# Attention energies as pairs of 64-partition products, softmax by half and batch

**Trace summary.** The page is one execution under the profiler, slowest core; times in us unless marked ns, Lnnn a source line. Parts: engine busy times, 40 slices in busy tenths (PEclk is TensorE's granted clock), DMA queues, the critical chain, the costliest instruction groups (busy, mean ns, idle before and its releaser), DMA issues.

```text
span 47.8 us, 1137 instructions; the slowest of 8 cores (47.0 to 47.8 us)
## 1 busy us (share of the span) xinstructions
PE 42.8 (90%) x317; PEld 37.7 (79%) x317; DVE 27.2 (57%) x88; ACT 26.1 (55%) x76; POOL 22.9 (48%) x33
## 2 busy tenths in 40 slices
PE   0997999999969999979999999999999999999800
PEld 1995999898654556759999999999978889999600
DVE  0400839897876786986739997989835006030120
ACT  0092226499999949699997998999050000000000
POOL 2600040136755294090889999999999400000000
PEclk9999999999999999999999999999999999999999
DMA  0079721895889999989710000000000000422003
GB/s 0 4 214 297 155 99 19 254 111 132 235 274 305 343 325 291 339 305 329 315 69 0 14 0 0 0 7 0 0 0 0 0 0 0 150 83 87 23 3 107
DMA packets 3030, 5.84 MB, mean 122 GB/s; under 512 B 336, under 2 KB 1872, under 8 KB 3024
## 3 DMA queue, kind: packets, MB, share of 16 engines
q1 hardware_dynamic: 2592, 5.38, 37.0%
q10 hardware_dynamic: 432, 0.39, 3.6%
HBM read 5.24 MB, written 0.52 MB: 121 GB/s over the span
## 4 chain that ended last, share of the span: by engine, by line
PE 72%; ACT 9%; DMA 7%; issue 3%; DVE 2%; ACTq 0%; DVEq 0%
PE bank L808 8%; PE bank L820 8%; PE bank L813 8%; PE bank L683 8%; PE bank L685 8%; PE bank L684 8%; DMA qk_sb<-qk 7%; ACT prob L355 7%; PE bank L751 5%; PE bank L842 4%; PE bank L736 4%; PE bank L760 2%; PE bank L778 2%; PE bank L851 2%; PE bank L715 2%
## 5 line engine op out<-in xcount | busy, mean ns | idle before, releaser
L683 PE MATMUL bank<-b_hi,hgt_hi 128*128 128x256 f32 (+1 forms) x24 | 7.6, 316 | 0.0
L685 PE MATMUL bank<-b_hi,hgt_lo 128*128 128x256 f32 (+1 forms) x24 | 7.6, 316 | 0.0
L684 PE MATMUL bank<-b_lo,hgt_hi 128*128 128x256 f32 (+1 forms) x24 | 7.6, 316 | 0.0
L296 POOL TENSOR_TENSOR b_lo<-b_raw,b_hi 128x512 fp32r<-128x512 f32 x6 | 7.6, 1288 | 0.0
L842 PE MATMUL bank<-const-bfloat16-1.0 128*128 128x128 bf16 x57 | 5.8, 278 | 1.1 <-PEq L32 1.1
L842 PEld LDWEIGHTS bank<-const-bfloat16-1.0 128*128 128x128 bf16 x57 | 5.3, 129 | 1.2 <-issue 1.1
L355 ACT ACTIVATE prob<-bank,minus_max 128x128 f32<-128x128 f32 x16 | 5.4, 424 | 1.0 <-DVE minus_max L490 1.0
L614 DVE TENSOR_TENSOR result<-bank,signed_x 128x256 f32<-128x256 f32 x4 | 1.6, 422 | 7.6 <-PE bank L685 7.6
L292 POOL TENSOR_TENSOR a_lo<-a_raw,a_hi 128x512 fp32r<-128x512 f32 x4 | 5.0, 1290 | 0.0
L808 PE MATMUL bank<-xft_hi,a_hi 128*128 128x256 f32 x32 | 4.5, 283 | 0.4 <-ACT xft_hi L391 0.4
L683 PEld LDWEIGHTS bank<-b_hi,hgt_hi 128*128 128x128 f32 x24 | 4.5, 188 | 0.4
(11 more groups left out here) (92 smaller groups left out, 84.7 us busy)
## 6 DMA issues: line engine op xcount, KB each, us to landing
b_raw<-b SPq DMA_DIRECT2D x4, 512.0 KB, 11.8
a_raw<-a SPq DMA_DIRECT2D x3, 512.0 KB, 9.4
a_raw<-a SPq DMA_DIRECT2D x2, 256.0 KB, 4.2
out<-result SPq DMA_DIRECT2D x4, 128.0 KB, 1.8
x_sb<-x ACTq DMA_DIRECT2D x2, 128.0 KB, 4.4
x_sb<-x SPq DMA_DIRECT2D x2, 128.0 KB, 4.2
vs_sb<-vs SPq DMA_DIRECT2D x1, 129.0 KB, 5.0
qk_sb<-qk SPq DMA_DIRECT2D x1, 128.0 KB, 3.4
```

Of the source, the lines that this page charges most:

```text
L296: nc.gpsimd.tensor_tensor(b_lo[:, j], b_raw[:, j], b_hi[:, j].bitcast(F32), ALU.subtract).then_inc(b_lo_made, 1)
L683: nc.tensor.matmul(dst, hi_l, hi_r, start=start, stop=False)
L684: nc.tensor.matmul(dst, hi_l, lo_r, start=False, stop=False)
L685: return nc.tensor.matmul(dst, lo_l, hi_r, start=False, stop=stop)
```

**Old kernel.**

| what | before |
|---|---|
| median time | 49.58 us |
| profiled execution: its own time | 49.63 us |
| its span, slowest core | 47.8 us |
| TensorE matmul busy | 42.8 us (90%) |
| VectorE busy | 27.2 us (57%) |
| ScalarE busy | 26.1 us (55%) |
| GpSimd busy | 22.9 us (48%) |
| spans of the eight cores | 47.0 to 47.8 us |

**Computes.**

```python
# x: (32, 64, 512), ctx: (32, 64, 128)
def xattn(up, down, Wq, Wk, Wv, Wskip):                 # up = layernorm(x), down = ctx
    q = einsum('oc,bcn->bon', Wq, up)
    k = einsum('oc,bcm->bom', Wk, down)
    v = einsum('oc,bcm->bom', Wv, down)
    energy = einsum('bcn,bcm->bnm', q, k) / sqrt(64)
    attention = softmax(energy, axis=-1)                # over the 128 columns m
    return einsum('oc,bcn->bon', Wskip, up) + einsum('bnm,bcm->bcn', attention, v)
x = x + tanh(g_xattn[0]) * xattn(layernorm(x), ctx, ...)
# then scores = xf @ Wr.T, top 16 of 64 experts, their softmax as gates,
# h = xf @ A (rank 16), out = (h * gates) @ B, scaled by 2
x = x + tanh(g_ffn[0]) * ffn(layernorm(x), A, B, Wr)
```

**Change tried.**

`g_bd` with its zeroes is replaced by a compact `gk` of half the columns, filled by one copy per tile in place of two. The energies of a half (two chunks) are now eight products of 64 partitions by 128 columns, alternating between the upper and the lower batch and between two banks. The unit of softmax work becomes (half, batch) in place of (chunk): its maxima, exponentials, reciprocals and divisions cover two chunks of one batch. One filler block of 14 products becomes 7. The two tanh activations move from after `copy_v` to ahead of the first exponentials, the skip product (0, 1) to after the energies of tile 1, the skip product (1, 1) between the two turns of tile 0, and one VectorE `add_eps` to before the first maximum.

```diff
--- before.py
+++ after.py
@@ -86,7 +86,7 @@
     minus_half = sb("minus_half", [P, 1])
     rstd = per_tile("rstd", [P, 1])
     xn = per_tile("xn", [P, N + 1])
-    g_bd = sb("g_bd", [P, TILES, 2, M])
+    gk = sb("gk", [P, TILES, M])
     ones = nc.const_aps.tensor(1.0, (P, P), BF16)
     v = sb("v", [P, TILES, P])
     minus_max = per_tile("minus_max", [P, CHUNKS, 2])
@@ -126,7 +126,8 @@
 
     bank = [stack.enter_context(nc.psum_tensor(f"bank{n}", [P, 512], F32)) for n in range(8)]
 
-    ps_e = [[bank[0], bank[1], bank[2], bank[6]], [bank[3], bank[4], bank[0], bank[2]]]
+
+    ps_e = [[bank[0], bank[1], bank[2], bank[6]], [bank[3], bank[4], bank[0], bank[1]]]
     ps_g = [bank[4], bank[6]]
     ps_m = bank[6]
     ps_v = bank[5]
@@ -135,10 +136,10 @@
     ps_pt = [[bank[5], bank[6]], [bank[5], bank[6], bank[0]]]
 
     ps_y_first = bank[7]
-    ps_y = [[ps_y_first[:, 0:N // 2], ps_y_first[:, N // 2:N]], [bank[3][:, 0:N // 2], bank[1][:, 0:N // 2 + 1]]]
+    ps_y = [[ps_y_first[:, 0:N // 2], ps_y_first[:, N // 2:N]], [bank[3][:, 0:N // 2], bank[2][:, 0:N // 2 + 1]]]
 
     xf_parts = [[(0, 1), (2, 3)], [(0, 1), (2, 3)]]
-    ps_xt = [[bank[2], bank[4]], [bank[0], bank[5]]]
+    ps_xt = [[bank[1], bank[4]], [bank[0], bank[5]]]
 
     def part_columns(t, part):
         return slice(xf_parts[t][part][0] * P, (xf_parts[t][part][-1] + 1) * P)
@@ -172,7 +173,6 @@
     stored = sem("stored")
 
     constants_made = sem("constants_made")
-    zeroed = sem("zeroed")
     a_lo_made = sem("a_lo_made")
     first_b_lo_made = sem("first_b_lo_made")
     a1_lo_made = sem("a1_lo_made")
@@ -280,9 +280,11 @@
                 pool.wait_ge(ln2_step[t], 1)
                 nc.gpsimd.tensor_tensor(rstd_f[t][:], variance[t][:], minus_half[:], ALU.pow).then_inc(ln2_step[t], 1)
 
-            def divide(t, q):
-                pool.wait_ge(rec_made[t], q + 1)
-                nc.gpsimd.tensor_tensor(prob_n[t][:, q], prob[t][:, q], prob_rec[t][:, q].unsqueeze(2).to_broadcast([P, 2, M]),
+            def divide(t, u):
+                h, b = divmod(u, 2)
+                own = slice(h * HALVES, (h + 1) * HALVES)
+                pool.wait_ge(rec_made[t], u + 1)
+                nc.gpsimd.tensor_tensor(prob_n[t][:, own, b], prob[t][:, own, b], prob_rec[t][:, own, b:b + 1].to_broadcast([P, HALVES, M]),
                                         ALU.mult).then_inc(norm_made[t], 1)
 
 
@@ -348,19 +350,21 @@
                 act.wait_ge(*((scores_copied, 1) if j == 0 else (gates_made[1], 1)))
                 nc.scalar.activation(ps_b[j][:], b_raw[:, j], ACT.Copy).then_inc(b_copied, 1)
 
-            def exps(t, q):
-
-                act.wait_ge(max_made[t], q + 1)
-                for b in range(2):
-                    w = nc.scalar.activation(prob[t][:, q, b, :], ps_e[t][q][:, b * M:(b + 1) * M], ACT.Exp,
-                                             bias=minus_max[t][:, q, b:b + 1], accum_out=ps_e[t][q][:, 2 * M + b:2 * M + b + 1])
+            def exps(t, u):
+                h, b = divmod(u, 2)
+                act.wait_ge(max_made[t], u + 1)
+                for n in range(HALVES):
+                    q = h * HALVES + n
+                    w = nc.scalar.activation(prob[t][:, q, b, :], ps_e[t][u][:, n * M:(n + 1) * M], ACT.Exp,
+                                             bias=minus_max[t][:, q, b:b + 1], accum_out=ps_e[t][u][:, HALVES * M + n:HALVES * M + n + 1])
                 w.then_inc(exp_made[t], 1)
 
             def divide_last():
 
-                q = CHUNKS - 1
-                act.wait_ge(rec_made[0], q + 1)
-                for b in range(2):
+                u = CHUNKS - 1
+                h, b = divmod(u, 2)
+                act.wait_ge(rec_made[0], u + 1)
+                for q in range(h * HALVES, (h + 1) * HALVES):
                     w = nc.scalar.activation(prob_n[0][:, q, b], prob[0][:, q, b], ACT.Copy, scale=prob_rec[0][:, q, b:b + 1])
                 w.then_inc(act_norm_made, 1)
 
@@ -414,19 +418,15 @@
             act.wait_ge(m_made, 1)
             nc.scalar.activation(qk_bd[:], ps_m[:, 0:P], ACT.Copy, scale=float(C) ** -0.5).then_inc(qk_made, 1)
 
-            act.wait_ge(zeroed, 1)
             for t in range(TILES):
                 act.wait_ge(g_made[t], 1)
-                for b in range(2):
-                    own = slice(b * C, (b + 1) * C)
-                    w = nc.scalar.activation(g_bd[own, t, b, :], ps_g[t][own, 0:M], ACT.Copy)
-                w.then_inc(g_copied[t], 1)
+                nc.scalar.activation(gk[:, t], ps_g[t][:, 0:M], ACT.Copy).then_inc(g_copied[t], 1)
+            tanh()
             exps(0, 0)
             exps(0, 1)
             exps(0, 2)
             exps(0, 3)
             copy_v()
-            tanh()
             exps(1, 0)
             divide_last()
             exps(1, 1)
@@ -466,8 +466,6 @@
 
         @block.vector
         def _(dve):
-            nc.vector.memset(g_bd[:], 0.0).then_inc(zeroed, 1)
-
             def statistics(t, s):
                 dve.wait_ge((x0_in if t == 0 else x1_in)[s], 16)
                 nc.vector.bn_stats(stats[t][:, s, :], x[t][:, s * N // 2:(s + 1) * N // 2]).then_inc(ln1_step[t], 1)
@@ -485,22 +483,24 @@
                 dve.wait_ge(rstd_made[t], 1)
                 nc.vector.tensor_scalar(xn[t][:, cols], x[t][:, cols], mean_var[t][:, 0:1], rstd[t][:], ALU.subtract, ALU.mult).then_inc(xn_made[t], 1)
 
-            def largest(t, q):
-                dve.wait_ge(e_made[t], q + 1)
-                nc.vector.tensor_reduce(minus_max[t][:, q, :], ps_e[t][q][:, 0:2 * M].rearrange("p (b m) -> p b m", m=M),
+            def largest(t, u):
+                h, b = divmod(u, 2)
+                dve.wait_ge(e_made[t], u + 1)
+                nc.vector.tensor_reduce(minus_max[t][:, h * HALVES:(h + 1) * HALVES, b], ps_e[t][u][:, 0:HALVES * M].rearrange("p (n m) -> p n m", m=M),
                                         axis=AX_X, op=ALU.max, negate=True).then_inc(max_made[t], 1)
 
-            def divide(q):
+            def divide(u):
 
                 t = TILES - 1
-                dve.wait_ge(rec_made[t], q + 1)
-                for b in range(2):
-                    w = nc.vector.tensor_scalar(prob_n[t][:, q, b], prob[t][:, q, b], prob_rec[t][:, q, b:b + 1], None, ALU.mult)
-                w.then_inc(last_norm_made, 1)
-
-            def reciprocals(t, q):
-                dve.wait_ge(exp_made[t], q + 1)
-                nc.vector.reciprocal(prob_rec[t][:, q, :], ps_e[t][q][:, 2 * M:2 * M + 2]).then_inc(rec_made[t], 1)
+                h, b = divmod(u, 2)
+                dve.wait_ge(rec_made[t], u + 1)
+                for q in range(h * HALVES, (h + 1) * HALVES):
+                    nc.vector.tensor_scalar(prob_n[t][:, q, b], prob[t][:, q, b], prob_rec[t][:, q, b:b + 1], None, ALU.mult).then_inc(last_norm_made, 1)
+
+            def reciprocals(t, u):
+                h, b = divmod(u, 2)
+                dve.wait_ge(exp_made[t], u + 1)
+                nc.vector.reciprocal(prob_rec[t][:, h * HALVES:(h + 1) * HALVES, b], ps_e[t][u][:, HALVES * M:HALVES * M + HALVES]).then_inc(rec_made[t], 1)
 
             def copy_pt(t, first, last):
 
@@ -622,8 +622,8 @@
             normalize(0, slice(P, N))
             statistics(1, 1)
             statistics(1, 0)
+            add_eps(1, 1)
             largest(0, 0)
-            add_eps(1, 1)
             mean(1)
             largest(0, 1)
             largest(0, 2)
@@ -691,26 +691,32 @@
                 if t == TILES - 1:
                     w.then_inc(v_made, 1)
 
-            def energies(t, q):
-                if q == 0:
+            def energies(t, h):
+
+                if h == 0:
                     pe.wait_ge(g_copied[t], 1)
-
-                if q < 2:
-                    pe.wait_ge(xn_made[t], q + 1)
-                if (t, q) == (0, 3):
-
+                if (t, h) == (0, 1):
                     pe.wait_ge(g_copied[1], 1)
-                if (t, q) in ((1, 2), (1, 3)):
-
-                    pe.wait_ge(rec_made[0], 1 if q == 2 else 3)
-                nc.tensor.matmul(ps_e[t][q][:, 0:2 * M], xn[t][:, q * P:(q + 1) * P],
-                                 g_bd[:, t].rearrange("p b m -> p (b m)"), start=True, stop=True).then_inc(e_made[t], 1)
+                if (t, h) == (1, 1):
+                    pe.wait_ge(rec_made[0], 2)
+                for n in range(HALVES):
+                    q = h * HALVES + n
+                    if q < 2:
+                        pe.wait_ge(xn_made[t], q + 1)
+                    for b in range(2):
+                        own = slice(b * C, (b + 1) * C)
+                        w = nc.tensor.matmul(ps_e[t][2 * h + b][:, n * M:(n + 1) * M], xn[t][own, q * P:(q + 1) * P], gk[own, t],
+                                             start=n == 0, stop=n == HALVES - 1)
+                        if n == HALVES - 1:
+                            w.then_inc(e_made[t], 1)
 
             def skip(t, s):
 
                 if (t, s) == (1, 0):
 
```

(16 more changed lines are left out.)

**Effect.** New time over old: 0.9919, so faster.

The changed kernel is faster by 0.8%: the ratio of its time to that of the kernel before is 0.9919, with a 95% interval of 0.9895 to 0.9944. On the 49.62 us that the kernel before took in the same comparison (median of 20 runs) that is 0.40 us less. The ratio leaves out executions in which one core ran late, 6 of the 20 of the kernel before and 10 of the 20 of the changed kernel; over all of them the medians are 49.62 and 49.55 us, and whether the change makes such executions more frequent was not tested.

A forecast was written before the change was run, and what follows sets the result against it. ScalarE's exponentials were taken to set the pace from about 9 to 13.7 us, then TensorE from tile 0's second turn to the end. The 0.47 us gap, bounded by VectorE's copy, gave 49.58 - 0.45 = 49.1 us, range 48.5 to 49.8 us.

The forecast's parts named there:

- one idle gap of TensorE filled: Before the second turn of tile 0, one skip product fills TensorE's 0.47 us idle, giving about 0.45 us.
- off the path by themselves: Energies at an estimated 1.3 us per tile, before 1.89 us, gain nothing alone, since TensorE must wait for the softmax.
- hides in TensorE's wait: The skip product behind the shorter energies was to fit into TensorE's wait for the softmax; no size given.
- Tanh, forecast to bring ScalarE's division 0.2 us earlier: The tanh pair leaves ScalarE's chain, so the division at 12.66 us comes about 0.2 us earlier.
- The gain is kept to the end, by a dense chain: The about 0.45 us was to last to the kernel's end, as the products behind follow densely.
- the limit of the gain: VectorE's copy of the turned probabilities, 13.71 to 14.40 us, moves 0.3 to 0.5 us earlier and bounds the gain.
- The way to a slower kernel: TensorE idles about 1 us near 10 us, the granted clock falls, about 50.8 us; slower by over 2%: chance 0.1.

**Why the prediction was right, and where it was not.**

The forecast was 49.1 us, 0.45 us less than before, from one idle gap of TensorE filled. The time fell by 0.40 us (ratio 0.9919, interval 0.9895 to 0.9944), and the main cause is that gap.

**The main cause: skip product (1, 1) fills TensorE's wait ahead of the second turn of the probabilities.** Before, TensorE idled 0.47 us there, waiting for ScalarE's division, and then ran two skip products before the first attention product. With one of them moved into the wait, the distance from the second turn to the attention product is 1.00 us in place of 1.43 us. The move was forecast to be worth the gap, and both tests agree on its part: made alone in the kernel before, it gives a ratio of 0.995 (0.9917 to 0.9984); taken alone out of the changed kernel, it leaves 1.0002 (0.9978 to 1.0026), so nothing of the gain. In that second test the second turn also started 0.16 us later than in the changed kernel, which is not explained, so the gap alone is worth less than the whole gain: in the stage from the first normalization to the first expert product the move by itself gave 0.22 us of the 0.35 us that all the changes gave.

**The pairs of products are off the path by themselves: right.** The forecast estimated 1.3 us per tile from the attention products; 1.26 us was measured for tile 1 up to the next product, against 1.77 us for the wide ones of the same core before (10.56 to 12.33 us). The changed kernel with all three moves undone took 1.000 times the time before: its TensorE stood idle 0.57 us ahead of the first turn and 0.70 us ahead of the second. The Trainium skill, in TensorEngine Tiling (Array Packing), section Theoretical Speedup, gives up to twice the rate where a dimension is 64 or less; the trace shows 1.77 / 1.26 = 1.4 times here.

**What the pairs do is make room for the other moves, and I had only half of that.** The forecast said that skip product (0, 1), moved behind the energies of tile 1, hides in TensorE's wait behind the shorter energies, which holds: the first turn starts 3.27 us after the first exponential with the move and without it. It did not say that the move would cost time without them. With all three moves and the wide energies the kernel took 1.003 (0.999 to 1.0071): the first turn began 3.89 us after the first exponential in place of 3.56 us. With the two other moves alone it took 0.9948 (0.9917 to 0.9979). The changed kernel's 0.9919 is lower, but the intervals overlap; by the stage the changed kernel takes 13.38 us from the first normalization to the first expert product on the cores that waited least for x, against 13.51 us with those two moves alone and 13.73 us before. So most of the gain needs no pairs, and the pairs with their order of work add about 0.13 us, by one profiled execution of each.

**Tanh, forecast to bring ScalarE's division 0.2 us earlier: right in the changed kernel, but only together with the pairs, and missing from the sum.** The forecast said that the tanh pair leaves ScalarE's chain and that the division comes earlier by its 0.2 us. Moved alone, with the wide energies, it gave a ratio of 0.9995 (0.996 to 1.0029) and 0.07 us in the stage: the first exponential of tile 1 then has to wait for its maximum, which is done 2.92 us after the first exponential of tile 0. With the pairs that maximum is done after 2.75 us. The division then ends 4.36 us after the first exponential with tanh in its old place and 4.17 us with tanh early, against 4.40 us before. So the pairs alone give 0.04 us, tanh alone 0.07 us, and both 0.23 us, and the second turn follows the division. The forecast did not say that the move of tanh needs the pairs, and its sum had no term for it.

**The gain is kept to the end, by a dense chain: wrong.** The step that failed is the claim that the products behind the first attention product would shift with it. The distance from there to the first expert product grew from 5.84 to 6.01 us. Nor was the chain dense before: TensorE waited 0.36 us for ScalarE ahead of the first expert product, as it does now. The turn of tile 1 now waits for GpSimd's division, 0.25 us after its end on every core (0.44 us before, when TensorE itself was late), so that it starts 14.78 - 14.11 = 0.67 us behind the attention product in place of 15.67 - 15.09 = 0.58 us; the next attention product starts 15.43 - 14.78 = 0.65 us behind it, against 16.26 - 15.67 = 0.59 us, as it now comes 0.14 us behind the end of ScalarE's copy of the second turned probabilities (0.42 us before). I had also made VectorE's copy of the turned probabilities the limit of the gain. The copy moved as forecast, by 0.4 us counted from the normalization (0.3 to 0.5 us), but it was not the limit of the attention product, which starts 0.60 us behind its end (14.11 - 12.83 - 0.68): counted from the first exponential, that product came 0.66 us earlier (4.43 + 1.00 against 4.66 + 1.43), more than the 0.45 us of the sum.

**A loss that the forecast left out.** The first exponential starts 1.96 us behind the normalization, on the cores that waited least for x, against 1.81 us before. The 0.15 us appears in all three kernels with the pairs and in none of the five without, the kernel before among them. The moved add_eps looks like the cause, but the rows show another. TensorE and VectorE on core 4 of the changed kernel:

```profile
7.35 0.88 PE L708 MATMUL bank<-gk,xn 64*128 64x128 f32 x8 [0.87 <-DVE xn L484]
8.17 0.13 DVE L476 TENSOR_SCALAR stats<-stats 128x1 f32<-128x1 f32 x1
8.30 0.42 DVE L489 TENSOR_REDUCE minus_max<-bank 128x2 f32<-128x256 f32 x1
```

and VectorE on core 1, where the statistics came late and the energies had been done for 0.29 us:

```profile
8.04 0.14 DVE L476 TENSOR_SCALAR stats<-stats 128x1 f32<-128x1 f32 x1
8.09 0.42 DVE L489 TENSOR_REDUCE minus_max<-bank 128x2 f32<-128x256 f32 x1
```

Behind add_eps the first maximum can start within 0.05 us, as on core 1; on core 4 it took 0.13 us, because it waited for the energies. A unit of two chunks needs the products of both: its last one is recorded as ending 1.34 us behind the normalization, where the first wide chunk's ended at 1.16 us (TensorE's ends are modelled, in the same way for both), and the maximum starts 0.11 us after that end on core 4 as on core 5, where VectorE stood idle 0.81 us for it. So the larger unit sets the loss of 0.15 us. On cores 1 to 3, whose statistics came late, the first exponential starts 0.89 us behind the second of these statistics in place of 0.83 us before, so that the moved add_eps costs about 0.06 us there. Neither was changed by itself in a run.

So the total came out close in part by luck, because errors cancelled: 0.66 us won from the first exponential to the first attention product, 0.15 us lost ahead of it and 0.17 us behind it, where the forecast had 0.45 us and no losses.

**The way to a slower kernel did not come.** The forecast's strongest rival was a fall of the granted clock while TensorE waits for about 1 us near 10 us. TensorE did wait there, for 0.4 to 0.7 us, and the granted clock stayed at 1.000 on seven cores and 0.999 on one, the upper of its two levels (2.4 GHz). The Trainium skill, in TensorE: Matmul & The Clock Gate, section What's actually happening, has the clock follow how busy TensorE was of late. The trace agrees so far as it goes: at these waits the clock stayed up, and with skip product (1, 1) put back, where TensorE idles 0.69 us once more, it read 1.000 on seven cores and 0.992 on one.

**What stays open.** With the wide energies VectorE's copy of the first turned probabilities starts 1.11 to 1.15 us behind that turn, whatever else was moved; in the changed kernel 0.87 us, and there VectorE is busy with a maximum until then. The traces do not say why the wide energies delay the turn's release. In the changed kernel with skip product (1, 1) put back, the second turn starts 0.42 us after the end of ScalarE's division and in the others, where it waits for that division, after 0.25 us; this 0.17 us is not explained either.

**What to carry to other kernels.**

An idle gap in front of an engine's wait is filled by independent work that already stands behind the wait; its worth is the length of the gap, less what the next waiter then loses, so trace the producers of the next two waits as well (here a GpSimd division took back 0.22 of 0.44 us). Shortening work in front of a wait gains nothing by itself (1.000 here), but it sets how much can be put there: the same skip product was free behind 1.26 us of energies and pushed the turn back by 0.33 us behind 1.80 us of them. Before counting an instruction as saved from a full engine, look whether its successor waits for something that ends at the same time: moving tanh gave 0.07 us while the next exponential waited for its maximum, and 0.19 us once that maximum came earlier. And a larger unit of work starts later (here 0.15 us), as its first consumer waits for all of its parts.

**What the runs showed of the hardware.**

- Products of 64 partitions that alternate between the halves of the array reached 1.4 times the rate of full-height ones (16 records in 1.26 us for the work of 8 in 1.77 us), not twice.
- The first products behind a block of pairs take longer: the two value products behind the energies of tile 0 took 0.55 us (8.45 to 9.00 us on core 0 of the changed kernel) against 0.44 us behind wide energies (9.52 to 9.96 us on core 1 of the kernel before). The Trainium skill, in TensorEngine Tiling (Array Packing), section Key Properties, says that a change of tiling mode drains TensorE. The 0.11 us more agrees with a cost at that change, but the change was not measured by itself.
- From the end of a ScalarE or GpSimd division to the start of the turn that waited for it, 0.25 us passed in all kernels but one, which had 0.42 us. The distance is not the same for all products: to the first expert product, which waits for a copy of ScalarE, it was 0.14 us in all eight kernels.
